# Low part of nu from two f16 tiles, its first factor made by ScalarE, in a new order of work

## The chip, the cores and the metric

The kernel runs on all 8 cores of one Trainium2 chip; each core takes 4 of the 32 images and no core waits for another. The metric is the device time of one execution in microseconds (us), that of the slowest core. TensorE (PE) multiplies matrices, VectorE (DVE), ScalarE (ACT) and GpSimd (POOL) work elementwise, and SyncE (SP) only issues DMAs. ACT issues DMAs too, in its own order of instructions.

## The reference

Two blocks follow each other: an attention block with a depthwise convolution and an MLP (L0), and a block with a factorisation of non-negative matrices by convolution, then a token MLP (L1). What the change touches is the factorisation, 25 iterations of this:

```python
def step(h, _):
    recon = conv2d(h, wt, HEADS)            # 3x3, 6 groups of 16 channels
    nu = x / jnp.maximum(recon, EPS)
    h = h * conv2d(nu, wp, HEADS)
    h = h / jnp.maximum(h.sum(axis=1, keepdims=True), EPS)
    return (h, None)
h, _ = lax.scan(step, h, None, length=ITERS)   # ITERS = 25
```

Behind it, `x + h` goes into a layer norm and the token MLP; that x is the result of the first block.

## The kernel before

**Stages.** Three functions run one after the other: `attention_block`, `nnmf` (the factorisation) and `token_mlp`. The change is in `nnmf`, and in one count of `token_mlp`.

**Lanes, rounds, units.** The 4 images of a core are two lanes of two images. A *round* is one iteration of one lane; the lanes take turns, so that there are 2 x 25 = 50 rounds, and round i+2 continues the lane of round i. A round has three *units* p = 0, 1, 2 of two channel groups each. Every f32 tile that TensorE multiplies is held as a high f16 part and a low f16 part (d = 0, 1), so that two f16 products stand for one of higher precision.

**One unit's way through a round.** In the order of the data, with the functions' names:

- `recon_mm` (L455, matmuls at L468 and L469; PE): the reconstruction into PSUM tile P1, 8 pairs of matmuls for the high part of h and 4 for the low one.
- `weigh` (L365, DVE, line L370): yw = max(recon, eps) / x, in effect the inverse of nu.
- `logarithm` (L316) and `nu_high` (L322), both ACT: yy = ln(yw), and the high part of nu, exp(-yy), into the f16 tile ns.
- `residual` (L377, DVE): yw = yw * nu_high, a value close to 1.
- `nu_low` (L383, DVE): the low part, (1 - yw) * nu_high, in one scalar_tensor_tensor that reads the f32 tile yw.
- `skew_nu_part` (DMA, issued by SP at L256 or by ACT at L336): copies half the partitions of ns, shifted, into nk. A unit needs 4 such copies: two parts d by two halves q.
- `corr_mm` (L475, L487 and L488; PE): the second convolution into P2, again 8 and 4 pairs.
- `update` (L386, line L395; L393 in a lane's first round; DVE): h = h * P2.
- For the whole round: `add` (L292, POOL) sums four groups of h, `sum_sofar` (L499) and `sum_up` (L507), both PE, make the channel sum from that and from unit 2, `clamp_sum`, `invert_sum`, `widen_inverse` (L400, L406, L413; DVE) invert it, and `spread_inverse` (L517, PE) spreads it. `keep_warm` (L448) issues matmuls whose result nobody reads, 7 of them ahead of the spread's wait.
- `normalise` (L419, DVE): h times that inverse.
- `split` (L329, ACT) makes h's high f16 part in hs; `low` makes its low part, on DVE (L426) for unit 1 and on POOL (L299) for units 0 and 2.
- `skew_h_part` (SP L263, ACT L343): 4 shifted copies per unit from hs to hk, which `recon_mm` of round i+2 waits for.

**What sets the order.** Every engine executes in order, and its order within a step is written out by hand in a function `step(b)`, one for each engine; `at(b, n)` means "for round b - n". So one step holds pieces of up to three rounds. Semaphore waits (`need`) stand in the functions. A matmul group of unit n waits until the unit two before it has left the same half of PSUM: `recon_mm` for `weighed`, `corr_mm` for `h_raw`. A DMA that waits holds back all that is queued behind it on its engine. TensorE's step before:

```python
recon_mm(pe, at(b, 0), 0, 0); corr_mm(pe, at(b, 1), 1, 1); recon_mm(pe, at(b, 0), 0, 1)
recon_mm(pe, at(b, 0), 1, 0); recon_mm(pe, at(b, 0), 1, 1); corr_mm(pe, at(b, 1), 2, 1)
recon_mm(pe, at(b, 0), 2, 0); sum_sofar(pe, at(b, 1)); recon_mm(pe, at(b, 0), 2, 1); sum_up(pe, at(b, 1))
spread_inverse(pe, at(b, 1), 7); corr_mm(pe, at(b, 0), 0, 0); corr_mm(pe, at(b, 0), 0, 1)
corr_mm(pe, at(b, 0), 1, 0); corr_mm(pe, at(b, 0), 2, 0)
```

**Loads beside the rounds.** At its start SP loads xs (x for `weigh`, L245), one DMA of 918 KB for each lane, and the first `weigh` waits for both. In steps 6 to 9 SP also reloads x2 for the token MLP (`load_x2`, L250), one DMA of 384 KB for each image.

## Time and profile before

| | us |
|---|---|
| time before, median of 3 runs | 1108.24 (1099.95 to 1113.74) |
| the profiled execution, its own time | 1104.1 |
| span of its slowest core (core 7) | 1102.3 |
| spans of the 8 cores | 1082.6 to 1102.3 |
| attention block, core 7 | 0 to 287 |
| factorisation, first to last `weigh`, core 7 | 298.3 to 1002.5 |

The span runs from the first to the last instruction of a core; 1.8 us of the execution's own time lie around it. All durations below are of core 7. "Idle before" is time in which an engine had nothing to execute, and the releaser is what it waited for last.

### The profile page before, as it was taken

What the parts mean: (1) busy time and instruction counts of PE and PEld (TensorE: products, weight loads), DVE (VectorE), ACT (ScalarE), POOL (GpSimd) and SP (SyncE); (2) the same over time, 40 slices, a digit from 0 to 9 for tenths busy, and PEclk for the clock granted to TensorE, in tenths of its full rate; (3) what the DMA queues carried; (4) which work ended last, traced back from release to release, by engine and by line L of the source; (5) the groups of instructions that cost most, each with busy time, mean ns of one, the idle gap of its engine ahead of it and who ended that gap; (6) DMA issues with size and microseconds to landing.
All of it is one profiled execution on the core that took longest, in us unless ns stands there. A gap on an engine that the chain in (4) does not pass through costs nothing.

```text
span 1102.3 us, 24909 instructions; the slowest of 8 cores (1082.6 to 1102.3 us)
## 1 busy us (share of the span) xinstructions
PE 936.5 (85%) x9601; PEld 669.1 (61%) x9601; DVE 846.3 (77%) x1409; ACT 454.9 (41%) x685; POOL 383.9 (35%) x396
## 2 busy tenths in 40 slices
...
GB/s 54 23 58 65 8 51 8 38 55 14 109 105 136 131 147 123 120 131 136 131 140 135 112 127 133 128 131 131 126 129 133 135 102 95 130 130 135 62 15 43
DMA packets 124340, 107.83 MB, mean 98 GB/s; under 512 B 38169, under 2 KB 119865, under 8 KB 124226
## 3 DMA queue, kind: packets, MB, share of 16 engines
...
q10 hardware_dynamic: 47040, 43.59, 12.0%
...
## 4 chain that ended last, share of the span: by engine, by line
PE 53%; DVE 26%; DMA 7%; issue 6%; ACT 3%; POOL 2%; ACTq 1%; SPq 0%; DVEq 0%; POOLq 0%
PE nn_P L468 10%; PE nn_P L469 9%; PE at_PC L1299 7%; PE nn_P L487 6%; DVE lo_hf L419 5%; PE nn_PS L507 4%; DMA nn_hk<-nn_hs 3%; DVE nn_ns L383 3%; PE nn_PS L517 3%; DVE lo_hf L395 2%; PE nn_PS L499 2%; DVE nn_yw L370 2%; DMA nn_nk<-nn_ns 2%; PE nn_P L488 2%; PE at_PL L1311 2%
## 5 line engine op out<-in xcount | busy, mean ns | idle before, releaser
L299 POOL TENSOR_TENSOR nn_hs<-lo_hf,nn_hs 128x512 f16<-128x512 f32 x96 | 123.8, 1289 | 445.1 <-ACT nn_hs L329 445.1
L487 PE MATMUL nn_P<-nn_nk,ho_stage 128*64 128x256 f16 x1800 | 235.7, 276 | 39.5 <-DVE lo_hf L395 17.4
L468 PE MATMUL nn_P<-nn_hs,fw_w 128*64 128x256 f16 x1728 | 237.3, 276 | 31.7 <-DMA nn_hk<-nn_hs 14.0
L469 PE MATMUL nn_P<-nn_hk,fw_w 128*64 128x288 f16 x1728 | 258.3, 293 | 0.0
L488 PE MATMUL nn_P<-nn_ns,ho_stage 128*64 128x256 f16 x1800 | 238.7, 278 | 0.0
L487 PEld LDWEIGHTS nn_P<-nn_nk,ho_stage 128*64 128x64 f16 x1800 | 186.9, 110 | 70.1 <-issue 62.4
L316 ACT ACTIVATE nn_yy<-nn_yw 128x612 f32<-128x612 f32 x150 | 106.5, 710 | 258.9 <-DVE nn_yw L370 247.2
L468 PEld LDWEIGHTS nn_P<-nn_hs,fw_w 128*64 128x64 f16 x1728 | 171.7, 110 | 66.8 <-issue 60.5
L488 PEld LDWEIGHTS nn_P<-nn_ns,ho_stage 128*64 128x64 f16 x1800 | 186.8, 110 | 0.5 <-issue 0.2
L370 DVE SCALAR_TENSOR_TENSOR nn_yw<-nn_P,nn_xs 128x612 f32<-128x612 f32 x150 | 118.6, 791 | 75.3 <-PE nn_P L469 65.3
L469 PEld LDWEIGHTS nn_P<-nn_hk,fw_w 128*64 128x64 f16 x1728 | 174.1, 111 | 1.0
L329 ACT ACTIVATE nn_hs<-lo_hf 128x512 f16<-128x512 f32 x144 | 90.8, 630 | 152.0 <-DVE lo_hf L419 115.5
L383 DVE SCALAR_TENSOR_TENSOR nn_ns<-nn_yw,nn_ns 128x612 f16<-128x612 f32 x150 | 122.9, 819 | 1.8
L395 DVE TENSOR_TENSOR lo_hf<-nn_P,lo_hf 128x512 f32<-128x512 f32 x144 | 98.7, 685 | 32.7 <-PE nn_P L488 32.7
L377 DVE TENSOR_TENSOR nn_yw<-nn_yw,nn_ns 128x612 f32<-128x612 f32 x150 | 118.2, 788 | 0.8 <-ACT nn_ns L322 0.8
L419 DVE TENSOR_TENSOR lo_hf<-lo_hf,nn_PS 128x512 f32<-128x512 f32 x150 | 102.0, 681 | 12.5 <-PE nn_PS L517 12.5
L322 ACT ACTIVATE nn_ns<-nn_yy 128x612 f16<-128x612 f32 x150 | 107.0, 713 | 4.8
L292 POOL TENSOR_TENSOR nn_acc<-nn_acc,lo_hf 128x256 f32<-128x256 f32 x100 | 72.6, 726 | 19.5 <-DVE lo_hf L393 2.8
L507 PEld LDWEIGHTS nn_PS<-ho_blk,lo_hf 128*128 128x128 f32 x400 | 52.5, 205 | 11.9 <-issue 11.9
L507 PE MATMUL nn_PS<-ho_blk,lo_hf 128*128 128x8 f32 x400 | 57.0, 269 | 0.0
L292 POOL TENSOR_TENSOR nn_acc<-lo_hf 128x256 f32<-128x256 f32 x50 | 39.0, 780 | 50.0 <-DVE lo_hf L393 42.5
L1299 PE MATMUL at_PC<-at_xq,at_w1T 128*128 128x512 f16 x216 | 56.2, 379 | 0.0
...
## 6 DMA issues: line engine op xcount, KB each, us to landing
nn_nk<-nn_ns ACTq DMA_DIRECT2D x300, 76.5 KB, 2.4
nn_nk<-nn_ns SPq DMA_DIRECT2D x300, 72.2 KB, 2.0
nn_hk<-nn_hs SPq DMA_DIRECT2D x288, 72.0 KB, 2.1
nn_hk<-nn_hs ACTq DMA_DIRECT2D x288, 68.0 KB, 2.3
...
nn_xs<-xn_scratch SPq DMA_DIRECT2D x2, 918.0 KB, 8.1
at_x<-in_x SPq DMA_DIRECT2D x4, 384.0 KB, 4.0
...
```

What stands on the lines that cost most here:

```text
L299: e.tensor_tensor(hs[lane(i)][:, part(p, 1), 0:A_COLS], hf[lane(i)][:, unit(p), :], hs[lane(i)][:, part(p, 0), 0:A_COLS], ALU.subtract).th ...
L370: e.scalar_tensor_tensor(yw[lane(i)][p][:, :, :], recon_of(i, p), EPS * H_SCALE * W_SCALE, xs[lane(i)][:, unit(p), :], ALU.max, ALU.mult). ...
L377: e.tensor_tensor(y, y, ns[lane(i)][:, part(p, 0), :], ALU.mult).then_inc(nu_back, 1)
L383: e.scalar_tensor_tensor(ns[lane(i)][:, part(p, 1), :], yw[lane(i)][p][:, :, :], 1.0, ns[lane(i)][:, part(p, 0), :], ALU.subtract, ALU.mul ...
L395: e.tensor_tensor(h, fresh, h, ALU.mult).then_inc(h_raw, 1)
L419: e.tensor_tensor(h, h, SPREAD.unsqueeze(1).broadcast_to((128, 2, A_COLS)), ALU.mult).then_inc(h_norm, 1)
L468: e.matmul(out[LOWER, 1:BC, rows_of(a)], w1[:, wp, a, g, LOWER], straight, start=new, stop=False, skip_group_check=True)
L469: mm = e.matmul(out[UPPER, :, rows_of(a)], w1[:, wp, a, g, UPPER], skewed, start=new, stop=False, skip_group_check=True)
L487: e.matmul(out[LOWER, :], w2[:, wp, a, g, LOWER], blocks(nk)[:, 0:AC, rows_of(a)], start=new, stop=False, skip_group_check=True)
L488: mm = e.matmul(out[UPPER, :], w2[:, wp, a, g, UPPER], blocks(ns)[:, 1:BC, rows_of(a)], start=new, stop=False, skip_group_check=True)
L507: mm = e.matmul(SUMS[:, PIXELS * t:PIXELS * t + PIXELS], hf[lane(i)][:, g, 128 * t:128 * t + 128], blk[:, :], start=False, stop=g == 5, sk ...
L1299: mm = e.matmul(PC[u % 2][:, :], w1T[wp_][0:rows, c, tile, :], t_[q][dp][0:rows, 16 * h + dy:16 * h + dy + 16, dx:dx + HW], start=k == 0, ...
```

## The change

**The low part of nu.** A new ACT function `nu_rest` computes r16 = 1 - yw as an f16 tile (an activation Identity with scale -1 and a bias tile of ones), and `nu_low` on DVE becomes a tensor_tensor whose two inputs and output are all f16. There are three r16 tiles, one for each unit, shared by both lanes; `nu_rest` of a unit therefore also waits for the `nu_low` of the round before.

**Who does what.** `low` is done by DVE for units 0 and 2 and by POOL for unit 1. ACT issues 6 instead of 12 copies in a round, SP 18 instead of 12.

**The order** of every engine's step is new. On TensorE `corr_mm` of unit 1 is now wholly in its own round's step and unit 2 wholly in the next one; `sum_up` stands ahead of `recon_mm` of unit 2, and the spread between its two parts. The warm-up matmuls are 5 ahead of `sum_up`'s wait for h and 6 ahead of the first `corr_mm`, instead of 7 ahead of the spread.

**Loads.** xs comes in 6 DMAs, one for each lane and unit, and each first `weigh` waits only for its own. x2 comes in 16 pieces of 96 KB, one for each step from 8 to 23.

```diff
@@ nnmf, tiles @@
+        r16 = [sb(f"r16{p}", [128, 2, B_COLS], F16) for p in range(UNITS3)]
+        one_c = sb("one_c", [128, 1])
@@ SP @@
-                sp.dma_start(xs[c][:, :, :], x_dram[c].rearrange("g p n -> p g n")).then_inc(x_loaded, 16)
+                for p in range(UNITS3):
+                    sp.dma_start(xs[c][:, unit(p), :], x_dram[c, unit(p)].rearrange("g p n -> p g n")).then_inc(part_copied[0][c][p], 16)
...
-            def load_x2(e, m):
-                e.dma_start(lo.xt[m][:, :], x2_dram[m]).then_inc(lo.x_loaded[m], 16)
+            X2_PIECES, X2_FIRST = 4, 8
+            def load_x2(e, n):
+                m, part_ = divmod(n, X2_PIECES)
+                cols = slice(PIX // X2_PIECES * part_, PIX // X2_PIECES * (part_ + 1))
+                e.dma_start(lo.xt[m][:, cols], x2_dram[m][:, cols]).then_inc(lo.x_loaded[m], 16)
...
-                skew_nu_part(sp, at(b, 0), 0, 1, 0); skew_nu_part(sp, at(b, 0), 2, 0, 0); skew_h_part(sp, at(b, 1), 0, 0, 0)
...
+                skew_h_part(sp, at(b, 2), 1, 1, 0); skew_nu_part(sp, at(b, 1), 2, 0, 1); skew_nu_part(sp, at(b, 1), 2, 0, 0)
+                skew_nu_part(sp, at(b, 1), 2, 1, 0); skew_h_part(sp, at(b, 2), 2, 0, 0); skew_h_part(sp, at(b, 2), 2, 0, 1)
+                skew_nu_part(sp, at(b, 0), 0, 0, 1); skew_h_part(sp, at(b, 2), 2, 1, 0); skew_h_part(sp, at(b, 2), 2, 1, 1)
+                skew_nu_part(sp, at(b, 0), 1, 0, 0); skew_nu_part(sp, at(b, 0), 0, 1, 0); skew_nu_part(sp, at(b, 0), 0, 0, 0)
+                skew_nu_part(sp, at(b, 0), 1, 1, 0); skew_h_part(sp, at(b, 1), 0, 0, 0); skew_h_part(sp, at(b, 1), 0, 0, 1)
+                skew_h_part(sp, at(b, 1), 0, 1, 0); skew_h_part(sp, at(b, 1), 0, 1, 1); skew_h_part(sp, at(b, 1), 1, 0, 0)
@@ ACT @@
+            def nu_rest(e, i, p):
+                need(e, nu_back, 3 * i + p + 1)
+                need(e, nu_lo, 3 * (i - 1) + p + 1)
+                e.activation(r16[p][:, :, :], yw[lane(i)][p][:, :, :], ACT.Identity, scale=-1.0, bias=one_c[:, :]).then_inc(nu_rest_, 1)
...
+                nu_rest(act, at(b, 1), 2); split(act, at(b, 2), 2); skew_nu_part(act, at(b, 1), 2, 1, 1)
+                logarithm(act, at(b, 0), 0); nu_high(act, at(b, 0), 0); logarithm(act, at(b, 0), 1); nu_high(act, at(b, 0), 1)
+                nu_rest(act, at(b, 0), 0); nu_rest(act, at(b, 0), 1); skew_nu_part(act, at(b, 0), 0, 1, 1)
+                skew_nu_part(act, at(b, 0), 1, 0, 1); skew_nu_part(act, at(b, 0), 1, 1, 1); split(act, at(b, 1), 0)
+                split(act, at(b, 1), 1); logarithm(act, at(b, 0), 2); nu_high(act, at(b, 0), 2)
+                skew_h_part(act, at(b, 1), 1, 0, 1); skew_h_part(act, at(b, 1), 1, 1, 1)
@@ DVE @@
             def nu_low(e, i, p):
-                need(e, nu_back, 3 * i + p + 1)
-                e.scalar_tensor_tensor(ns[lane(i)][:, part(p, 1), :], yw[lane(i)][p][:, :, :], 1.0, ns[lane(i)][:, part(p, 0), :],
-                                       ALU.subtract, ALU.mult, reverse0=True).then_inc(nu_lo, 1)
+                need(e, nu_rest_, 3 * i + p + 1)
+                e.tensor_tensor(ns[lane(i)][:, part(p, 1), :], r16[p][:, :, :], ns[lane(i)][:, part(p, 0), :], ALU.mult).then_inc(nu_lo, 1)
@@ PE @@
+                    keep_warm(e, P2[:, (3 * i + p) % 2, 0:A_COLS], warm)
...
-            def sum_up(e, i):
+            def sum_up(e, i, warm=0):
+                need(e, h_norm, 3 * i)
+                keep_warm(e, PS[:, 1, 256:512], warm)
                 need(e, h_raw, 3 * i + 3)
...
-                spread_inverse(pe, at(b, 1), 7); corr_mm(pe, at(b, 0), 0, 0); corr_mm(pe, at(b, 0), 0, 1)
+                sum_up(pe, at(b, 1), 5); recon_mm(pe, at(b, 0), 2, 0); spread_inverse(pe, at(b, 1)); recon_mm(pe, at(b, 0), 2, 1)
+                corr_mm(pe, at(b, 0), 0, 0, 6); corr_mm(pe, at(b, 0), 0, 1); corr_mm(pe, at(b, 0), 1, 0)
```

**TensorE, between the channel sum and its spread.** The place is the middle of the factorisation. `nn_PS` is the PSUM tile of the sum and of its spread, `nn_sx` the widened inverse, `lo_hf` is h, `ho_start_s` feeds the warm-up matmuls, `fw_w` and `ho_stage` are the weights. Before:

```order
L469 MATMUL nn_P<-nn_hk,fw_w 64x9x32
L507 MATMUL nn_PS<-ho_blk,lo_hf 128x8 x4
L448 MATMUL nn_PS<-ho_start_s,fw_w 128x256 x7
L517 MATMUL nn_PS<-ho_ident,nn_sx 128x128 x2
L487 MATMUL nn_P<-nn_nk,ho_stage 64x256
```

Now, up to the first matmuls of `recon_mm` of unit 2, of which 16 stand there ahead of the spread:

```order
L502 MATMUL nn_P<-nn_ns,ho_stage 64x256
L513 MATMUL nn_PS<-ho_blk,nn_acc 128x8 x2
L461 MATMUL nn_PS<-ho_start_s,fw_w 128x256 x5
L523 MATMUL nn_PS<-ho_blk,lo_hf 128x8 x4
L481 MATMUL nn_P<-nn_hs,fw_w 64x8x32
L482 MATMUL nn_P<-nn_hk,fw_w 64x9x32
L481 MATMUL nn_P<-nn_hs,fw_w 64x8x32
```

And the rows at which these 16 end:

```order
L481 MATMUL nn_P<-nn_hs,fw_w 64x8x32
L482 MATMUL nn_P<-nn_hk,fw_w 64x9x32
L532 MATMUL nn_PS<-ho_ident,nn_sx 128x128 x2
L481 MATMUL nn_P<-nn_hs,fw_w 64x8x32
L482 MATMUL nn_P<-nn_hk,fw_w 64x9x32
```

Before, only the 7 warm-up matmuls stand between the sum and its spread; now `recon_mm` of unit 2, high part, stands there, and the warm-up matmuls (now L461) have moved ahead of the sum.

**DVE, from the widened inverse to the next round's first `weigh`.** The digits behind the names are the tile's lane (and unit, for yw). Before:

```order
L413 COPY nn_sx<-nn_si 128x256
L377 TENSOR_TENSOR nn_yw01<-nn_yw01,nn_ns0 128x612
L419 TENSOR_TENSOR lo_hf1<-lo_hf1,nn_PS 128x512
L383 SCALAR_TENSOR_TENSOR nn_ns0<-nn_yw01,nn_ns0 128x612
L419 TENSOR_TENSOR lo_hf1<-lo_hf1,nn_PS 128x512
L395 TENSOR_TENSOR lo_hf0<-nn_P2,lo_hf0 128x512
L419 TENSOR_TENSOR lo_hf1<-lo_hf1,nn_PS 128x512
L377 TENSOR_TENSOR nn_yw02<-nn_yw02,nn_ns0 128x612
L426 TENSOR_TENSOR nn_hs1<-lo_hf1,nn_hs1 128x2x256
L383 SCALAR_TENSOR_TENSOR nn_ns0<-nn_yw02,nn_ns0 128x612
L395 TENSOR_TENSOR lo_hf0<-nn_P2,lo_hf0 128x512
L370 SCALAR_TENSOR_TENSOR nn_yw10<-nn_P11,nn_xs1 128x612
```

Now:

```order
L426 COPY nn_sx<-nn_si 128x256
L397 TENSOR_TENSOR nn_ns0<-nn_r161,nn_ns0 128x612
L432 TENSOR_TENSOR lo_hf1<-lo_hf1,nn_PS 128x512 x2
L384 SCALAR_TENSOR_TENSOR nn_yw02<-nn_P10,nn_xs0 128x612
L439 TENSOR_TENSOR nn_hs1<-lo_hf1,nn_hs1 128x2x256
L408 TENSOR_TENSOR lo_hf0<-nn_P2,lo_hf0 128x512
L391 TENSOR_TENSOR nn_yw02<-nn_yw02,nn_ns0 128x612
L432 TENSOR_TENSOR lo_hf1<-lo_hf1,nn_PS 128x512
L408 TENSOR_TENSOR lo_hf0<-nn_P2,lo_hf0 128x512
L397 TENSOR_TENSOR nn_ns0<-nn_r162,nn_ns0 128x612
L384 SCALAR_TENSOR_TENSOR nn_yw10<-nn_P11,nn_xs1 128x612
```

`weigh` of unit 2 (nn_yw02) has moved behind the spread, `low` of unit 0 follows it, and `normalise` of unit 2 (the single L432) stands behind `residual` of unit 2.

## Rows read from the trace of the kernel before

**Rows 1.** The page's head and busy time by engine:

```profile
span 1102.3 us, 24909 instructions; the slowest of 8 cores (1082.6 to 1102.3 us)
...
PE 936.5 (85%) x9601; PEld 669.1 (61%) x9601; DVE 846.3 (77%) x1409; ACT 454.9 (41%) x685; POOL 383.9 (35%) x396
```

**Rows 2.** Windows, core 7: stretch, length, busy per engine, clock, DMA share, GB/s:

```profile
384.20:399.00 14.80, 12.51 (x169) 10.34 (x168) 11.64 (x20) 6.21 (x10) 4.84 (x5) 1.00 0.54 143
399.00:417.80 18.80, 15.30 (x169) 12.59 (x167) 11.77 (x19) 7.06 (x11) 4.83 (x5) 0.83 0.48 131
...
433.60:450.90 17.30, 14.10 (x169) 11.59 (x168) 11.79 (x20) 6.32 (x10) 4.82 (x5) 0.90 0.53 143
...
464.44:599.75 135.31, 124.37 (x1672) 103.36 (x1671) 117.18 (x190) 61.04 (x91) 46.59 (x50) 1.00 0.48 134
```

**Rows 3.** Timeline of TensorE, one round; start, duration, line, tiles, [idle before]:

```profile
506.08 0.68 PE L517 MATMUL nn_PS<-ho_ident,nn_sx 128*128 128x128 f32 x4 [0.19 <-DVE nn_sx L413]
506.69 0.30 PE L487 MATMUL nn_P<-nn_nk,ho_stage 128*64 128x256 f16 x1
...
508.80 0.27 PE L488 MATMUL nn_P<-nn_ns,ho_stage 128*64 128x256 f16 x1
509.53 0.27 PE L487 MATMUL nn_P<-nn_nk,ho_stage 128*64 128x256 f16 x1 [0.47 <-DVE lo_hf L395]
...
510.87 0.27 PE L468 MATMUL nn_P<-nn_hs,fw_w 128*64 128x256 f16 x1 [0.27 <-DMA nn_hk<-nn_hs]
...
513.08 0.27 PE L468 MATMUL nn_P<-nn_hs,fw_w 128*64 128x256 f16 x1
...
514.45 0.38 PE L487 MATMUL nn_P<-nn_nk,ho_stage 128*64 128x256 f16 x2
...
517.56 1.06 PE L507 MATMUL nn_PS<-ho_blk,lo_hf 128*128 128x8 f32 x8
...
519.59 0.35 PE L517 MATMUL nn_PS<-ho_ident,nn_sx 128*128 128x128 f32 x1 [0.19 <-DVE nn_sx L413]
```

**Rows 4.** Timeline of DVE, the same round:

```profile
504.15 0.80 DVE L370 SCALAR_TENSOR_TENSOR nn_yw<-nn_P,nn_xs 128x612 f32<-128x612 f32 x1
505.14 0.17 DVE L400 TENSOR_SCALAR nn_sc<-nn_PS 128x16 f32<-128x16 f32 x1 [0.19 <-PE nn_PS L507]
...
506.80 0.69 DVE L419 TENSOR_TENSOR lo_hf<-lo_hf,nn_PS 128x512 f32<-128x512 f32 x1 [0.16 <-PE nn_PS L517]
507.40 0.79 DVE L383 SCALAR_TENSOR_TENSOR nn_ns<-nn_yw,nn_ns 128x612 f16<-128x612 f32 x1
508.11 0.68 DVE L419 TENSOR_TENSOR lo_hf<-lo_hf,nn_PS 128x512 f32<-128x512 f32 x1
508.70 0.68 DVE L395 TENSOR_TENSOR lo_hf<-nn_P,lo_hf 128x512 f32<-128x512 f32 x1
```

**Rows 5.** Timeline of ACT, the same round (ACTq: ACT issuing a DMA):

```profile
504.98 0.71 ACT L316 ACTIVATE nn_yy<-nn_yw 128x612 f32<-128x612 f32 x1 [1.54 <-DVE nn_yw L370]
505.73 0.71 ACT L322 ACTIVATE nn_ns<-nn_yy 128x612 f16<-128x612 f32 x1
506.47 0.49 ACTq L336 DMA_DIRECT2D nn_nk<-nn_ns  x1
```

**Rows 6.** The line L256: SP's copies of nu, durations of an issue:

```profile
L256 SPq DMA_DIRECT2D nn_nk<-nn_ns x300: 461/462/2104, 300.7 to 1010.0; - x150
```

**Rows 7.** The page's DMA issues: KB each, us from issue to landing:

```profile
nn_nk<-nn_ns SPq DMA_DIRECT2D x300, 72.2 KB, 2.0
...
nn_xs<-xn_scratch SPq DMA_DIRECT2D x2, 918.0 KB, 8.1
...
lo_xt<-x_scratch SPq DMA_DIRECT2D x4, 384.0 KB, 4.4
```

**Rows 8.** Timeline of DVE, first weigh, and an earlier 288-element tensor_tensor:

```profile
286.15 0.45 DVE L79 TENSOR_TENSOR mw_w<-mw_w2r,mw_w 128x288 f16<-128x288 f32 x1
...
298.28 1.50 DVE L370 SCALAR_TENSOR_TENSOR nn_yw<-nn_P,nn_xs 128x612 f32<-128x612 f32 x2 [9.23 <-DMA nn_xs<-xn_scratch]
```

More of the change, by code:

```diff
@@ L302, in step @@
             def step(b):
-                low(pool, at(b, 2), 2); add(pool, at(b, 1), 1); add(pool, at(b, 1), 2); add(pool, at(b, 1), 3)
-                low(pool, at(b, 1), 0)
+                add(pool, at(b, 1), 1); add(pool, at(b, 1), 2); add(pool, at(b, 1), 3); low(pool, at(b, 1), 1)
             for b in range(SLOTS + DEPTH):
```

52 lines of the change are left out of this document (21 added, 31 removed).

## The prediction

> **What bounds the kernel now.** I read the busy shares first. TensorE is busy 85% of the span and DVE 77% [rows 1]. The windows then say where the time lies: ten rounds at full clock take 135.31 us, 13.53 us each, and in one of them TensorE is busy 12.43 and DVE 11.72 us [rows 2]. So no engine is full. The 50 rounds are some 700 of the 1102 us, and a tenth of a microsecond in a round is worth 5 us.
>
> TensorE's timeline shows where a round's own waits are [rows 3]. Between the start of the channel sum (517.56) and that of its spread (519.59) lie 2.03 us. The sum itself takes 1.06. The rest is DVE's clamp, reciprocal and widening, and only warm-up matmuls fill it. The second wait stands ahead of unit 2's `corr_mm` (509.53). It waits for `update` of unit 0, which DVE starts at 508.70 because three operations stand ahead of it [rows 4]. The busy 12.43 us of a round contain 7 warm-up matmuls, so TensorE's real work is less still.
>
> The windows also show four slow rounds, 384.20 to 450.90: 66.7 us instead of 54.1, one of them at a granted clock of 0.83 [rows 2]. In these SP loads x2, 384 KB at once, 4.4 us to landing where a copy of nu takes 2.0 [rows 7]. And the first `weigh` waits 9.23 us for xs [rows 8].
>
> **What the change does to a round.** I lay out one new round from the rows, with 0 at the start of `weigh` of unit 0. The steps between two starts are: a 612-element DVE operation 0.71 and a 512-element one 0.60 (507.40 to 508.11 to 508.70 [rows 4]); `weigh` to logarithm 0.83 (504.15 [rows 4] to 504.98 [rows 5]); one activation to the next 0.75 and its result to a DMA issue 0.74 [rows 5]; a DMA issue 0.5 [rows 6]; issue to landing 2.0 on SP's queue [rows 7]; 20 pairs of the second convolution 2.2, so 0.11 a pair, and 12 pairs of the first 1.37, 0.46 for its low part alone (513.08 to 514.45); `update`'s start to the matmul that it lets go 0.83 (508.70 to 509.53 [rows 3, 4]).
>
> The new `nu_low` is in no row, as no DVE row has two f16 inputs. From above it costs what it costs now, 0.79 long and 0.71 to the next (L383 [rows 4]). From below I take the tensor_tensor of 288 elements, 0.45 us [rows 8], as what half of 612 elements would take if f16 went two at a time; that is 0.39 to the next. I take the lower value because the inputs are half as many bytes as those of L383, and keep both ends. The Trainium skill (VectorE: DVE Perf Modes, "The perf-mode tier table") gives a tensor_tensor on 16-bit tiles in SBUF twice the rate of one on f32; no run here shows it yet. A `nu_rest` is priced as the activations of the same 612 elements, 0.71 [rows 5].
>
> *Loop one, nu.* DVE: `weigh` 0 at 0, `low` 2 at 0.71, `weigh` 1 when its matmuls are done, 1.65. ACT: logarithm 0 at 0.83, exp 0 at 1.58, logarithm 1 at 2.5, exp 1 at 3.25, `nu_rest` 0 at 4.0. `nu_low` 0 runs from 4.75 to 5.15. Now SP's queue: it holds the copy of the high part, q = 0, behind that of the low part, so it is issued at 5.7 and lands at 7.75, and `corr_mm` 0 starts at about 7.9. Before, that copy left straight behind the exponential. From there 24 pairs (2.6), a gap at the change of convolution, and 12 pairs plus their drain (1.9) lead to the next `weigh` 0. The gap is 0.35: now unit 2's 8 pairs, begun at 509.53, would end at 510.4, and the first convolution begins at 510.87 behind a DMA [rows 3]. That makes 12.7 to 12.8.
>
> *Loop two, the sum.* Unit 2's `corr_mm` ends about 3.0 behind `weigh` 0, and `sum_sofar` and five warm-up matmuls cover the 0.83 that `update` takes. The sum runs at 4.0 to 5.0, the clamp starts at 5.1, just behind `nu_low` 0. `recon_mm` of unit 2 (0.95) fills TensorE while DVE inverts, the spread starts at 6.1, `normalise` 0 at 6.8, `weigh` 2 at 8.0, `low` 0 from 8.7 to 9.4. SP issues its two copies at 9.45 and 9.95, the second lands at 12.0, and `recon_mm` 0, low part, starts at 12.15, `weigh` 0 at 12.85.
>
> *Loop three, DVE.* exp 2 ends at 10.4, and behind `weigh` 2 come `residual` 2, `normalise` 2, `update` 1, `nu_low` 2: 0.71 + 0.60 + 0.60 + 0.39 lead to `weigh` 0 at 12.7.
>
> Three chains of different engines end within 0.2 us of each other, and any of them may be late in a given round, so the mean lies above the longest. I add 0.15 for that and take 13.0 for a round: **0.53 less, times 48 rounds, 25 us.**
>
> What covers what: the extra activation work (3 x 0.75 a round) takes the place of six DMA issues (6 x 0.5) that leave ACT, which has room as it is busy 6.1 of 13.5 us [rows 2]. Behind the new waits on ACT stand, for units 0 and 1, three copies and the two splits, which `low` and the logarithm of unit 2 wait for; for unit 2, the split of unit 2 and the next logarithm 0, which it would delay only if `residual` 2 came 1.3 us late. SP gets 18 issues, 9 to 10 us of 13; behind `low` 0 stand two copies of unit 0, two of unit 1's and then both of nu 2, six issues at 0.5, so nu 2's high part lands at 9.45 + 2.5 + 2.05 = 14.0. `corr_mm` 2 wants it at 14.3, when the 12 pairs of unit 1 are through behind the next `weigh` 0. That cover is 0.3 us thick. Moving one `low` from POOL to DVE costs DVE 0.60; with the three shorter `nu_low` (3 x 0.32) DVE still gains 0.36. The four added warm-up matmuls (0.5 us) stand ahead of waits of about their length, and cost nothing unless these waits vanish.
>
> **The loads.** xs: the first `weigh` needs only 306 of 1836 KB. All of it landed in 11 us, so 306 KB take 1.9 plus the 2.0 that a small copy takes: it starts near 291.5 instead of 298.28, **6.5 us saved**; bounds 0 (if the pieces share the engines evenly and all end together) and 7.2. x2: the four slow rounds cost 12.6 us. A quarter-size piece costs a quarter of the 2.4 us by which a full load lands later than a copy, 0.6, in 16 rounds, if nothing hides it (9.6 us), and nothing if slack does. I take 5.6: **7 us saved**; bounds 3 and 12.6. At the end of the factorisation nothing overlaps, so three `nu_rest` with their hops lengthen the last two rounds: 1 us lost.
>
> A rule that speaks against the new queue order is in the Trainium skill (DMA: Bandwidth & Descriptors, "Rules for kernel authors"): two transfers to disjoint halves of the partitions share the same DMA engines and serialise, and dealing DMAs over SP and ACT only saves issue time. By it nothing is lost in transfer by moving six copies to SP, only their issue time, which the walk above counts.
>
> **Sum.** 1104.1 (the profiled execution) - 25.4 - 6.5 - 7 + 1 = 1066.2. The median of the runs shown, 1108.24, lies 4 us above the profiled execution; I forecast between the two bases, **1068**.
>
> **The rivals.**
>
> *The f16 product runs at the old rate.* Then `nu_low` 0 ends 0.3 later and loops one and three are 0.3 longer: round 13.27 on average, total 1104.1 - 12.5 - 12.5 = 1079. For it: no row with such inputs. Against it: the cost of the DVE rows follows their element count, with no other term that f16 would leave in place. Chance 0.12.
>
> *SP's queue takes over.* If an issue takes 0.6 instead of 0.5, as the longest issue of 2.1 us says that some do [rows 6], the six issues ahead of unit 2's copy make `corr_mm` 2 late by 0.2 to 0.4, and with it `update` 2, the sum, `low` 0 and so the queue again: a loop of its own of 13.2 to 13.5. Total 1104 less 1 to 16 for the rounds and 12.5 for the loads and the end: 1076 to 1090. For it: 18 issues and a cover of 0.3 us. Against: most issues are at the minimum of 0.46. Chance 0.2.
>
> *Slower: the detour of unit 0's copies starves TensorE.* `corr_mm` 0 now waits for exp, residual, activation, product, two issues and a landing. Where copies land in 3.5 instead of 2.0 us (a full x2 load takes 4.4 [rows 7]), TensorE idles 1.5 us more per round just behind the spread, and may then fall from 2.4 to 1.2 GHz, as it did in the rounds of 0.83 to 0.90 [rows 2], which took 3.8 to 5.3 us more than others. It decides if the copies' usual landing rises above about 3 us, which 18 copies on one queue could bring. Rounds then average 14.2: 1104 + 32 - 12.5 = 1124. Before, the same wait had the high part's early copy as slack. Against it: the DMA engines are busy at 0.48 only. Chance 0.08.
>
> **How the numbers follow.** The forecast's own case (round 12.7 to 13.15) has 0.6 and gives, with the loads' bounds, 1050 to 1078. With the rate rival and the queue rival the range reaches to 1090; below, a round of 12.7 with the loads' best bounds gives 1104 - 40 - 19 = 1045. Range 1046 to 1092. A measurement can tell about 2% here, 22 us, so faster means below 1086. Forecast's case, rate rival and two thirds of the queue rival are faster, reduced a little for a walk in which every cover is thin: faster 0.78, within 2% 0.14, slower 0.08.
>
> **What would show it.** In the new profile: rounds (clamp to clamp) of 12.8 to 13.1 at clock 1.00; `nu_low` rows of 0.45 to 0.5 us; a spread that no longer waits for the widened inverse; `corr_mm` 0 waiting for a DMA behind its warm-up matmuls; `recon_mm` 0, low part, waiting for a copy of h; the first `weigh` near 291.5; no round above 15 us in steps 8 to 23. The forecast is wrong if rounds stay above 13.4, if `corr_mm` 2 waits for SP's copy by more than 0.3, or if the granted clock falls more often than before.

## The result, and the profile of the changed kernel

The changed kernel takes 1123.01 us (median of 4 runs, 1122.22 to 1123.85), beside 1105.59 us of the kernel before (1099.95 to 1113.74): ratio 1.0119, interval 1.0069 to 1.0169. The forecast of 1068, "faster", is wrong, and 1123 lies outside its range. Ratios and intervals, here and below, come from the runs in the faster of two states that the chip shows, and the times given are medians of all runs. The profiled execution of the changed kernel took 1122.22 us, and its slowest core is core 2. The page's head, the busy shares and the chain that ended last, by engine and by line:

```profile
span 1120.5 us, 25575 instructions; the slowest of 8 cores (1099.9 to 1120.5 us)
...
PE 931.3 (83%) x9801; PEld 674.2 (60%) x9801; DVE 837.2 (75%) x1458; ACT 566.1 (51%) x835; POOL 370.2 (33%) x348
...
PE 29%; SPq 13%; DMA 11%; DVE 8%; issue 6%; ACT 5%; POOL 2%; ACTq 1%; POOLq 0%; DVEq 0%
SPq L269 10%; DMA nn_nk<-nn_ns 7%; PE nn_P L501 6%; PE nn_P L481 4%; PE nn_P L482 4%; PE nn_PS L523 3%; DMA nn_hk<-nn_hs 3%; PE nn_PS L532 3%; DVE lo_hf L432 3%; DVE nn_yw L384 2%; PE nn_PS L461 2%; PE nn_PS L513 2%; PE nn_P L502 2%; SPq L262 2%; ACT nn_hs L343 2%
```

The same line by engine in the page of the kernel before:

```profile
PE 53%; DVE 26%; DMA 7%; issue 6%; ACT 3%; POOL 2%; ACTq 1%; SPq 0%; DVEq 0%; POOLq 0%
```

The span is 18.2 us above that of [rows 1], and all of it is in the rounds. Measured on DVE from the first clamp to the last, they take 721.5 us (312.53 to 1034.00) where they took 700.9 (315.48 to 1016.38); the start is 3.0 us shorter and the rest 0.6 longer. The median round went from 13.64 to 14.55 us. TensorE, DVE and POOL are less busy (ACT, which now makes r16, is more), and SP's issues (SPq) and landings (DMA) make up 24% of the chain where they made up 7%. In 33 of the 49 intervals between clamps the chain holds more than 2 us of SP's issues; before, in none.

49 rounds at 0.91 us more would be 45 us. The total grew by 20.6 only: the kernel before has nine long rounds at a granted clock of 0.83 to 0.92 (three of the four in [rows 2] and six later ones), the changed kernel two at 0.90, and beyond 49 medians the rounds of the one add up to 32.7 us, those of the other to 8.7. The forecast has no term for the six later ones.

The windows that answer to the tenth-round window of [rows 2] have lost matmul time at full clock, so the clock isn't the cause (columns as in [rows 2]; over the whole span the cores' mean clock is even higher, 0.956 to 0.964 where it was 0.939 to 0.958):

```profile
700.00:840.00 140.00, 122.03 (x1654) 102.52 (x1654) 111.55 (x192) 79.53 (x116) 44.51 (x40) 1.00 0.51 125
464.00:600.00 136.00, 115.45 (x1529) 96.28 (x1526) 105.19 (x181) 75.25 (x109) 40.88 (x37) 0.99 0.50 125
```

The page's groups (busy, mean ns | idle before, releaser) say for what TensorE waits, and what the new product costs. The first row is of the kernel before:

```profile
L468 PE MATMUL nn_P<-nn_hs,fw_w 128*64 128x256 f16 x1728 | 237.3, 276 | 31.7 <-DMA nn_hk<-nn_hs 14.0
...
L481 PE MATMUL nn_P<-nn_hs,fw_w 128*64 128x256 f16 x1728 | 226.7, 273 | 50.7 <-DMA nn_hk<-nn_hs 43.6
L501 PE MATMUL nn_P<-nn_nk,ho_stage 128*64 128x256 f16 x1800 | 222.0, 276 | 46.3 <-DMA nn_nk<-nn_ns 21.0
...
L307 POOL TENSOR_TENSOR nn_hs<-lo_hf,nn_hs 128x512 f16<-128x512 f32 x48 | 74.7, 1556 | 435.3 <-ACT nn_hs L343 435.3
...
L337 ACT ACTIVATE nn_r<-nn_yw,nn_one_c 128x612 f16<-128x612 f32 x150 | 120.0, 800 | 92.8 <-DVE nn_yw L391 92.8
...
L300 POOL TENSOR_TENSOR nn_acc<-lo_hf 128x256 f32<-128x256 f32 x50 | 64.8, 1296 | 63.8 <-DVE lo_hf L406 39.8
L397 DVE TENSOR_TENSOR nn_ns<-nn_r,nn_ns 128x612 f16<-128x612 f16 x150 | 74.1, 494 | 2.7 <-ACT nn_r L337 2.3
```

64.6 us of waits for copies of h and nu, 1.3 us a round; for h it was 14.0 in the kernel before, and in the round of [rows 3] such a wait is 0.27. What holds the copies back is seen in the chain of waits, here over one round and the end of the one before (start, duration, what; the rows of 0.04 us between two issues are left out):

```profile
716.33 0.59 SPq L269
716.97 0.60 SPq L269
717.61 1.78 SPq L269
719.44 0.60 SPq L269
720.08 0.59 SPq L269
720.72 0.60 SPq L262
721.36 2.29 DMA nn_nk<-nn_ns
...
723.90 0.27 PE nn_P L501
...
725.40 0.54 PE nn_PS L513 x4
725.94 0.56 PE nn_PS L461 x5
726.50 0.80 PE nn_PS L523 x8
...
728.40 0.66 PE nn_PS L532 x4
...
729.69 0.68 DVE lo_hf L432
730.37 0.70 DVE nn_yw L384
731.07 0.61 DVE nn_hs L439
731.70 2.01 SPq L269
733.76 0.61 SPq L269
734.41 0.59 SPq L269
735.05 0.59 SPq L269
735.69 0.70 SPq L262
736.43 2.04 DMA nn_nk<-nn_ns
...
738.72 0.27 PE nn_P L501
```

This is the loop of the forecast's SP rival: copy of nu's unit 2, `corr_mm` 2, sum (L513, warm-up, L523), spread (L532), `normalise`, `weigh` 2, `low` 0 (L439), and SP's queue again. From the first low-part copy of h's unit 0 (716.97, 731.70) to the landing of nu's unit 2 SP issues six copies; the sixth starts where the DMA row starts. The forecast gave this stretch 4.55 us (2.5 and 2.05). Here it takes 6.7 and 6.8: issues that stand back to back start 0.64 us apart, and in each of the two one is long, 1.78 and 2.01. Over all 48 such stretches of the trace it takes 5.2 to 8.0 us and 6.36 in the mean, 4.05 to the start of the sixth issue and 2.31 for the landing.

On TensorE the first of these rounds waits three times for SP's copies (timeline; [idle before <-releaser]):

```profile
716.16 0.27 PE L501 MATMUL nn_P<-nn_nk,ho_stage 128*64 128x256 f16 x1 [0.56 <-DMA nn_nk<-nn_ns]
720.32 0.27 PE L481 MATMUL nn_P<-nn_hs,fw_w 128*64 128x256 f16 x1 [1.34 <-DMA nn_hk<-nn_hs]
723.90 0.27 PE L501 MATMUL nn_P<-nn_nk,ho_stage 128*64 128x256 f16 x1 [0.45 <-DMA nn_nk<-nn_ns]
```

L262 and L269, SP's copies of nu and h, each with its landings, beside [rows 6]:

```profile
L262 SPq DMA_DIRECT2D nn_nk<-nn_ns x400: 461/595/1802, 294.0 to 1028.5; - x134
...
DMA to landing us min/median/max: 1.9/2.1/4.5
...
L269 SPq DMA_DIRECT2D nn_hk<-nn_hs x480: 461/595/2027, 315.6 to 1017.8; - x160
...
DMA to landing us min/median/max: 1.9/2.1/4.1
```

The median issue is 595 ns where it was 462 [rows 6]. Over the steady rounds (330 to 990 us) I counted SP's issues in both traces: before 556 with a mean of 0.545 us, after 822 with 0.638; over 1 us are 28 and 51 of them, so 5 to 6% in either kernel. The landings' median is as before, but 13% of SP's copies now take over 3 us to land where 3% did.

In the 16 rounds in which SP also loads a piece of x2, that issue stands in the same run. They take 15.09 us in the mean, the others 14.54: 0.5 us each, some 8 us in all.

At the start the first `weigh` has its piece of xs early, and the second waits once more (timeline of DVE; [rows 8]):

```profile
291.60 0.80 DVE L384 SCALAR_TENSOR_TENSOR nn_yw<-nn_P,nn_xs 128x612 f32<-128x612 f32 x1 [3.29 <-DMA nn_xs<-xn_scratch]
293.87 0.80 DVE L384 SCALAR_TENSOR_TENSOR nn_yw<-nn_P,nn_xs 128x612 f32<-128x612 f32 x1 [1.48 <-DMA nn_xs<-xn_scratch]
```

### The profile page after: what moved, and what is told of

It reads as the page before. It is cut to its first block, busy times and chain, and to the rows that moved or that the text cites. A ratio compares the mean times of both kernels' runs of the same rounds, so it can differ in the third digit from the quotient of the medians.

```text
span 1120.5 us, 25575 instructions; the slowest of 8 cores (1099.9 to 1120.5 us)
## 1 busy us (share of the span) xinstructions
PE 931.3 (83%) x9801; PEld 674.2 (60%) x9801; DVE 837.2 (75%) x1458; ACT 566.1 (51%) x835; POOL 370.2 (33%) x348
## 4 chain that ended last, share of the span: by engine, by line
PE 29%; SPq 13%; DMA 11%; DVE 8%; issue 6%; ACT 5%; POOL 2%; ACTq 1%; POOLq 0%; DVEq 0%
SPq L269 10%; DMA nn_nk<-nn_ns 7%; PE nn_P L501 6%; PE nn_P L481 4%; PE nn_P L482 4%; PE nn_PS L523 3%; DMA nn_hk<-nn_hs 3%; PE nn_PS L532 3%; DVE lo_hf L432 3%; DVE nn_yw L384 2%; PE nn_PS L461 2%; PE nn_PS L513 2%; PE nn_P L502 2%; SPq L262 2%; ACT nn_hs L343 2%
## 5 line engine op out<-in xcount | busy, mean ns | idle before, releaser
L481 PE MATMUL nn_P<-nn_hs,fw_w 128*64 128x256 f16 x1728 | 226.7, 273 | 50.7 <-DMA nn_hk<-nn_hs 43.6
L501 PE MATMUL nn_P<-nn_nk,ho_stage 128*64 128x256 f16 x1800 | 222.0, 276 | 46.3 <-DMA nn_nk<-nn_ns 21.0
L482 PE MATMUL nn_P<-nn_hk,fw_w 128*64 128x288 f16 x1728 | 248.6, 289 | 1.0 <-issue 0.9
L502 PE MATMUL nn_P<-nn_ns,ho_stage 128*64 128x256 f16 x1800 | 223.7, 277 | 5.2 <-issue 5.2
L307 POOL TENSOR_TENSOR nn_hs<-lo_hf,nn_hs 128x512 f16<-128x512 f32 x48 | 74.7, 1556 | 435.3 <-ACT nn_hs L343 435.3
L337 ACT ACTIVATE nn_r<-nn_yw,nn_one_c 128x612 f16<-128x612 f32 x150 | 120.0, 800 | 92.8 <-DVE nn_yw L391 92.8
L432 DVE TENSOR_TENSOR lo_hf<-lo_hf,nn_PS 128x512 f32<-128x512 f32 x150 | 98.2, 683 | 31.0 <-PE nn_PS L532 31.0
L391 DVE TENSOR_TENSOR nn_yw<-nn_yw,nn_ns 128x612 f32<-128x612 f32 x150 | 118.5, 790 | 3.0 <-ACT nn_ns L330 1.4
L330 ACT ACTIVATE nn_ns<-nn_yy 128x612 f16<-128x612 f32 x150 | 107.0, 713 | 4.8
L300 POOL TENSOR_TENSOR nn_acc<-nn_acc,lo_hf 128x256 f32<-128x256 f32 x100 | 83.1, 831 | 45.4 <-DVE lo_hf L408 35.9
L300 POOL TENSOR_TENSOR nn_acc<-lo_hf 128x256 f32<-128x256 f32 x50 | 64.8, 1296 | 63.8 <-DVE lo_hf L406 39.8
L397 DVE TENSOR_TENSOR nn_ns<-nn_r,nn_ns 128x612 f16<-128x612 f16 x150 | 74.1, 494 | 2.7 <-ACT nn_r L337 2.3
L439 DVE TENSOR_TENSOR nn_hs<-lo_hf,nn_hs 128x512 f16<-128x512 f32 x96 | 68.9, 718 | 0.0
```

The source lines that it names most:

```text
L300: e.tensor_tensor(a[:, :], (a[:, :] if g > 1 else h[:, 0, :]), h[:, g, :], ALU.add).then_inc(summed, 1)
L337: e.activation(r16[p][:, :, :], yw[lane(i)][p][:, :, :], ACT.Identity, scale=-1.0, bias=one_c[:, :]).then_inc(nu_rest_, 1)
L391: e.tensor_tensor(y, y, ns[lane(i)][:, part(p, 0), :], ALU.mult).then_inc(nu_back, 1)
L432: e.tensor_tensor(h, h, SPREAD.unsqueeze(1).broadcast_to((128, 2, A_COLS)), ALU.mult).then_inc(h_norm, 1)
L481: e.matmul(out[LOWER, 1:BC, rows_of(a)], w1[:, wp, a, g, LOWER], straight, start=new, stop=False, skip_group_check=True)
L482: mm = e.matmul(out[UPPER, :, rows_of(a)], w1[:, wp, a, g, UPPER], skewed, start=new, stop=False, skip_group_check=True)
```

## The experiments

Ratios are to the kernel before, in brackets their 95% intervals. Each group of experiments ran on another chip with the kernel before beside it, at 1095 to 1108 us there, so compare ratios and not times. A percentage by which two experiments differ is the difference or quotient of their ratios, and is uncertain by 0.5 to 1. In the diffs calls that moved stand alone, on the queue or engine that the words name.

**1. Two copies back on ScalarE's queue** (the changed kernel, SP 16 issues, ACT 8).

```diff
-sp:  skew_h_part(sp, at(b, 1), 0, 0, 1); skew_h_part(sp, at(b, 1), 0, 1, 1)
+act: skew_h_part(act, at(b, 1), 0, 0, 1) behind split 1; skew_h_part(act, at(b, 1), 0, 1, 1) behind nu_high 2
```

> Changed kernel, but the two copies of the second half of h's unit 0 are issued by ACT (one behind the split of unit 1, one behind the exponential of unit 2) instead of SP: 16 on SP, 8 on ACT. Queue theory (SP's back-to-back issues at 0.64 us each, with one of 1.2 to 2.0 us in a burst, stand between low 0 and the copies of nu 2 and bound the round): two issues less in the loop, rounds 14.4 -> 13.1 to 13.6, total 1065 to 1090. Detour theory (nu_rest and the later nu copies of unit 0 bound it): that path is untouched, total 1113 to 1125. Transfer theory (the copies themselves are slower): untouched too, 1113 to 1125.

Measured: 1090.99 us, 0.9892 [0.985, 0.9935], median round 14.03. Two issues fewer on SP are worth 2.3%. The share of SP's issues in the chain falls from 13% to 2%; over 2 us of them stand in 5 intervals instead of 33. The stretch from `low` 0's copy to the landing of nu's unit 2, now five issues, takes 5.41 us in the mean instead of 6.36.

**2. The new order with the old low part** (no `nu_rest`, `nu_low` as before).

```diff
-nu_rest(act, at(b, 1), 2); nu_rest(act, at(b, 0), 0); nu_rest(act, at(b, 0), 1)
-need(e, nu_rest_, 3 * i + p + 1); e.tensor_tensor(..., r16[p], ns[...], ALU.mult)
+need(e, nu_back, 3 * i + p + 1); e.scalar_tensor_tensor(..., yw[...], 1.0, ns[...], ALU.subtract, ALU.mult, reverse0=True)
```

> Changed kernel with the low part of nu made as before, by one DVE operation on the f32 tile, no nu_rest on ACT; order, dealing and loads are the new ones. Queue theory: DVE 0.32 us per product slower, ACT shorter, but SP's queue bounds the round either way: within 10 us of the changed kernel, 1113 to 1130. Detour theory: the hop over ACT is gone, 0.5 us or more off each round, 1095 or less.

Measured: 1121.26, 1.0183 [1.012, 1.0246]. The two-factor product isn't what makes the changed kernel slow.

**3. The old order with 18 issues on SP** (the kernel before; the six copies of h, q = 1, each behind its q = 0 copy on SP).

```diff
-act: skew_h_part(act, ..., 1) for units 0, 1, 2, both parts
+sp:  skew_h_part(sp, ..., 1) for units 0, 1, 2, both parts
```

> Kernel before (order, low part, loads as they were) with only the dealing changed: the six second-half copies of h move from ACT to SP, each behind its first half, so SP issues 18 and ACT 6. Queue theory: copies of h and nu leave up to 0.64 us later per issue ahead of them, SP's queue is some 12 of 13.5 us full, and rounds grow by 0.3 to 1.0: 1120 to 1155. Other theories: 18 against 12 issues cost nothing, 1095 to 1112.

Measured: 1208.93, 1.0956 [1.0854, 1.1058], median round 16.21. The new dealing alone costs the old order 9.6%, more than the queue theory's 1120 to 1155: the new order takes most of that back. The page's row of the matmul that reads h:

```profile
L468 PE MATMUL nn_P<-nn_hs,fw_w 128*64 128x256 f16 x1728 | 241.5, 276 | 112.0 <-DMA nn_hk<-nn_hs 85.0
```

**4. Nu 2's copies first** (the changed kernel; on SP the two high-part copies of `nu` unit 2 ahead of the copies of `h` unit 1).

```diff
-sp: skew_nu_part(sp, at(b, 1), 2, 0, 1); skew_nu_part(sp, at(b, 1), 2, 0, 0)   behind skew_h_part(sp, at(b, 2), 1, 1, 0)
+sp: skew_nu_part(sp, at(b, 0), 2, 0, 1); skew_nu_part(sp, at(b, 0), 2, 0, 0)   ahead of skew_h_part(sp, at(b, 1), 1, 0, 0)
```

> Changed kernel with SP's two copies of nu's unit 2, high part, issued ahead of the two of h's unit 1 instead of behind them; 18 issues as before. Queue theory: the loop from low 0 to corr_mm 2 is two issues (1.28 us) shorter, while recon_mm 1 gets its copies 1.28 later, where the walk has 0.8 of slack: rounds 0.2 to 0.8 shorter, 1080 to 1112. If it is the number of issues and not their order that binds (SP full): 1113 to 1125. Detour theory: 1113 to 1125.

Measured: 1145.97, 1.0408 [1.0354, 1.0463]. This is slower than any of the expectations had it. The wait moved to h, whose copies of unit 1 now stand behind nu's, and is longer there:

```profile
L481 PE MATMUL nn_P<-nn_hs,fw_w 128*64 128x256 f16 x1728 | 228.1, 274 | 108.4 <-DMA nn_hk<-nn_hs 92.2
```

**5. 14 issues on SP, 10 on ACT** (experiment 1, and h of unit 2, q = 1, on ACT).

```diff
-sp:  skew_h_part(sp, at(b, 2), 2, 0, 1); skew_h_part(sp, at(b, 2), 2, 1, 1)
+act: skew_h_part(act, at(b, 2), 2, 0, 1) behind skew_nu_part 2; skew_h_part(act, at(b, 2), 2, 1, 1) behind nu_high 0
```

> As e1, and two more of SP's copies (second half of h's unit 2) on ACT, one behind the first copies of the step and one behind exp 0: 14 on SP, 10 on ACT. If SP's queue is still what bounds e1 (rounds 14.0): 13.4 to 13.7, total 1060 to 1080. If ACT, which then has 12 activations and 10 issues in a round, is the next bound: no gain or a loss, 1088 to 1110.

Measured: 1101.9, 1.0006 [0.9963, 1.0048], 1.1% worse than experiment 1. ACT has no room for them where they stand: between 464 and 830 us DVE waits 13.7 us for exp's result (`nn_ns` L330), and ACT stands idle 16.8 us ahead of L337 without a wait for another engine, which I read as its own issues.

**6. Four copies left out.** From the second turn on the q = 1 copies of h, units 0 and 2, are not made, so part of the skewed h is stale (SP 14, ACT 6).

```diff
-if not last(i):
+if not last(i) and not (q == 1 and p != 1 and not first(i)):
```

> Changed kernel that leaves out, from a lane's second turn on, four of SP's 18 copies in a round (the second half of h's units 0 and 2, high and low part), so recon_mm reads old values there; ACT keeps its 6. Queue theory: SP has 14 issues, and the round falls to what the walk gave without a queue, 12.7 to 13.2: total 1045 to 1068. If something other than the number of issues holds the new order (the detour, DVE, POOL): above 1090.

Measured: 1081.49, 0.9791 [0.9735, 0.9847], median round 13.96. Neither expectation came out: with 14 issues the median round is about that of experiment 1, so the number of issues alone doesn't hold it there. Experiment 16 is this kernel with unit 0's high-part copy in its early place, and has 13.17. The chain of waits holds late landings, with no long issue ahead of them:

```profile
780.49 3.02 DMA nn_hk<-nn_hs
...
793.83 4.24 DMA nn_hk<-nn_hs
```

**7, 8, 10. The loads alone, in the kernel before**: x2 in quarters (7), xs by units (8), both (10).

```diff
-e.dma_start(lo.xt[m][:, :], x2_dram[m])
+e.dma_start(lo.xt[m][:, cols], x2_dram[m][:, cols])
-sp.dma_start(xs[c][:, :, :], ...)
+for p in range(UNITS3): sp.dma_start(xs[c][:, unit(p), :], ...)
```

> Kernel before with only x2 loaded in 16 pieces of 96 KB in steps 8 to 23. The prediction's term: the four slow rounds (12.6 us over) go, 16 rounds get up to 0.6 each: 3 to 12.6 us saved, 1091 to 1101. Rival: each piece costs as much as it saves, as its issue on SP delays the copies behind it: within 3 us of before, or slower.

> Kernel before with only xs loaded in six pieces and each first weigh waiting for its own. The prediction's term: first weigh near 291.5 instead of 298.3, 6.5 us saved in the total. Rival: the pieces share the DMA engines and land together, or the next rounds wait for the later pieces: first weigh at 295 or later, or the time given back in the first two rounds.

> Kernel before with both loads in pieces (e7 and e8 together): if their gains add up, 0.2% and 0.7%, 1091 to 1096, and better than e1's 1.1% only by chance. If one takes the other's place: 1096 to 1101.

Measured: x2 1098.9, 0.9978 [0.9941, 1.0016]; xs 1101.98, 0.9934 [0.9898, 0.9971]; both 1093.5, 0.9896 [0.9855, 0.9936]. The pieces of xs are worth some 7 us (3 to 11 by the interval), and the first `weigh` starts as early as in the changed kernel (experiment 8):

```profile
290.59 0.80 DVE L370 SCALAR_TENSOR_TENSOR nn_yw<-nn_P,nn_xs 128x612 f32<-128x612 f32 x1 [2.87 <-DMA nn_xs<-xn_scratch]
```

The pieces of x2 bring 0.2% alone and 0.4% beside the other, neither clear of noise: the median round stays, and the slow rounds are spread, not gone (16.5 to 18.3 us turn up at other steps).

**9. Experiment 1 with the old low part.** The edit is that of experiment 2.

> e1 (new order, 16 issues on SP and 8 on ACT) with the low part made as before, without nu_rest. If the detour over ACT costs rounds once SP's queue is relieved: 1070 to 1082 against e1's 1091. If DVE's 0.32 us per product is worth more than the hop: 1095 to 1105. If neither is on the path: within 4 us of e1.

Measured: 1106.64, 1.0005 [0.9968, 1.0041], against 0.9892 with the new product. So the product is worth 1.1% as soon as SP's queue is shorter, and nothing that can be measured while the queue bounds the round (experiment 2).

**11. Unit 0's high-part copy back in its early place** (experiment 1, and on SP the copy of nu unit 0, high part, q = 0 right behind that of q = 1, no longer behind the low part's).

```diff
 sp: skew_nu_part(sp, at(b, 0), 0, 0, 1); 
+    skew_nu_part(sp, at(b, 0), 0, 0, 0); 
     skew_h_part(sp, at(b, 2), 2, 1, 0); skew_h_part(sp, at(b, 2), 2, 1, 1)
     skew_nu_part(sp, at(b, 0), 1, 0, 0); skew_nu_part(sp, at(b, 0), 0, 1, 0); 
-    skew_nu_part(sp, at(b, 0), 0, 0, 0)
```

> e1 with SP's copy of the high part of nu's unit 0, q = 0, issued right behind its sibling and no longer behind the low part's copy. Detour theory: corr_mm 0 starts 0.5 us or more earlier, total 10 to 25 us less, 1066 to 1081. If the path of h (low 0, its copies, recon_mm 0) bounds e1: within 5 us of 1091.

Measured: 1079.12, 0.9783 [0.9709, 0.9856], the fastest kernel of this study that computes all of the reference. Its window shows TensorE busy 129.71 of 140 us, where the changed kernel has 122.03:

```profile
700.00:840.00 140.00, 129.71 (x1760) 109.75 (x1756) 122.19 (x206) 85.80 (x125) 44.30 (x41) 1.00 0.54 132
```

**12. `low` 0 ahead of `weigh` 2 on DVE** (experiment 1).

```diff
-weigh(dve, at(b, 0), 2); low(dve, at(b, 1), 0)
+low(dve, at(b, 1), 0); weigh(dve, at(b, 0), 2)
```

> e1 with DVE's low of unit 0 ahead of weigh 2 instead of behind it. If the late copies of h's unit 0 (landings of 3 to 4.5 us in the chain) bound e1: their slack grows by up to 0.7 us, total 5 to 20 us less, 1071 to 1086. If DVE's chain over weigh 2, exp 2 and residual 2 binds: 0.3 to 0.6 a round longer, 1100 to 1120.

Measured: 1114.51, 1.0085 [1.0038, 1.0132], 1.9% worse. The copies of h leave earlier, but unit 2's logarithm and exponential start later, and between 464 and 830 us `residual` waits 19.0 us for them, where it waits 1.3 in experiment 1.

**13. The early copy alone, still 18 issues on SP** (the changed kernel with the edit of experiment 11).

> Changed kernel with its 18 and 6 issues, and only the copy of nu's unit 0 issued early as in e11. If the order of SP's issues is the fault: at or below e1, 1075 to 1092. If their number is (SP's queue full): 1105 to 1125, and the early copy pays only where the queue has room.

Measured: 1090.53, 0.996 [0.9916, 1.0004]: 1.6% better than the changed kernel by the place of one copy, with all 18 issues still on SP. The number of issues gives 2.3% (experiment 1), both together 3.4% (experiment 11); whether they overlap is within the noise.

**14. No warm-up matmuls ahead of these waits** (experiment 11).

```diff
-sum_up(pe, at(b, 1), 5); corr_mm(pe, at(b, 0), 0, 0, 6)
+sum_up(pe, at(b, 1)); corr_mm(pe, at(b, 0), 0, 0)
```

> e11 without its 11 warm-up matmuls in a round. In e11's chain they stand with 1.3 us a round. If TensorE's order bounds e11 and the clock stays: rounds 13.4 -> 12.6 to 13.0, 1045 to 1062. If the clock falls without them: mean clock below 0.93 and no gain, 1075 or more. If other chains bind at 13.4: within 5 us of 1079.

Measured: 1082.25, 0.9839 [0.9775, 0.9902]. In experiment 11's chain of waits they take 0.56 and 0.76, 1.3 us a round, yet without them nothing is gained: the median round is 13.7 instead of 13.4, and the cores' mean granted clock is 0.937 to 0.956 instead of 0.948 to 0.968.

**15. 15 issues on SP, 9 on ACT** (experiment 11, the copy of nu's unit 2, high part, q = 1, moved).

```diff
-sp:  skew_nu_part(sp, at(b, 1), 2, 0, 1)
+act: skew_nu_part(act, at(b, 0), 2, 0, 1) behind nu_high 2
```

> e11 with one more copy (nu's unit 2, high part, q = 1) on ACT behind exp 2: 15 on SP, 9 on ACT. If SP's queue still costs: 5 to 15 us less, 1064 to 1074. If ACT is as full as SP (as in the 14 and 10 of e5, 11 us worse than e1): 1079 to 1092.

Measured: 1136.84, 1.0331 [1.025, 1.0412]. Apart from the last, no round is under 14.1 us. DVE's row of the product between 464 and 830 us, here and (second fence) in experiment 11, shows for whom it waits:

```profile
L398 DVE TENSOR_TENSOR nn_ns<-nn_r,nn_ns 128x612 f16<-128x612 f16 x72 | 38.2, 531 | 33.3 <-ACT nn_r L337 33.2
```

```profile
L398 DVE TENSOR_TENSOR nn_ns<-nn_r,nn_ns 128x612 f16<-128x612 f16 x81 | 46.5, 574 | 6.8 <-ACT nn_r L337 5.3
```

One copy more in ACT's queue makes `nu_rest` late by over 1 us in each round (33.2 us in 24 rounds). Why one issue costs more than the two of experiment 5 isn't settled.

**16. Experiment 11 with the four copies of experiment 6 left out** (the same part of the skewed h is stale; SP 14, ACT 6).

> e11 that leaves out, from a lane's second turn on, the second-half copies of h's units 0 and 2 (two on SP's and two on ACT's queue), so recon_mm reads old values there: 14 on SP, 6 on ACT. If the queues still set e11's rounds: 12.9 or less, 1050 to 1062. If TensorE with its warm-up does: rounds stay at 13.4 and only late ones go, 1065 to 1078.

Measured: 1055.81, 0.9615 [0.954, 0.969]. The median round is 13.17 us and the shortest ones are 12.7, as long as the forecast's walk (12.7 to 12.85), but in a kernel with fewer copies and with unit 0's copy elsewhere. In the 16 rounds with a piece of x2 the mean is 13.6, in the others 13.3. The window:

```profile
700.00:840.00 140.00, 134.61 (x1842) 115.83 (x1838) 124.36 (x216) 88.93 (x130) 49.63 (x42) 1.00 0.48 116
```

**17. The control: the kernel before with the same four copies left out** (they left from ACT's queue there).

> This is the kernel before with the same four copies of h left out as in e16_e11_copies_left_out (q = 1 of units 0 and 2, both parts, from the second turn on; they left from ScalarE's queue here), so part of the skewed h is stale. It is the control for that run, which gave 0.9615. Theory (the old order is bound by its own walk of engines, and only the new order has something to gain from a lighter queue): 0.985 to 1.0, rounds of 13.3 to 13.5, and the two best kernels with these copies left out stand 2 to 4% apart. Rival (leaving four copies out of any order brings it, and the new order is worth nothing by itself): 0.96 to 0.975, rounds of 13.0.

Measured: 1127.18, 1.0152 [1.008, 1.0224], median round 14.17 instead of 13.64. Both theories missed. POOL now works at the moment of DVE's L383 (timeline of POOL, then of DVE, slowest core):

```profile
742.99 1.59 POOL L299 TENSOR_TENSOR nn_hs<-lo_hf,nn_hs 128x512 f16<-128x512 f32 x1 [1.33 <-ACT nn_hs L329]
744.54 1.28 POOL L292 TENSOR_TENSOR nn_acc<-lo_hf 128x256 f32<-128x256 f32 x1
```

```profile
743.47 1.75 DVE L383 SCALAR_TENSOR_TENSOR nn_ns<-nn_yw,nn_ns 128x612 f16<-128x612 f32 x1
```

This happens once in every round: of the 76 L383 between 464 and 830 us 26 take 1.75 us, all with POOL at work beside them, and 50 take 0.79, with a mean of 1.12; in the kernel before the mean is 0.80 (0.79 in [rows 4]). The 0.95 us are more than the 0.5 by which the round grew. POOL's other `low` of that round, with DVE at operations that read one input from PSUM, takes 1.17 us, this one 1.59. Why POOL comes at that moment is not shown; the split that it waits for has fewer issues of ACT around it. So the control doesn't show what a lighter queue is worth to the old order by itself. It does show that leaving copies out is no gain as such: experiment 16's 12.7 us are those of the new order.

## Why the prediction was wrong

**The step that failed: a DMA issue at 0.5 us, and a cover of 0.3 us built on it.** The issue is 0.64 when another stands in front of it, and one in 16 to 20 takes 1 to 2 us. The six issues with a landing that the walk put at 4.55 us took 6.36 in the mean, 1.55 of the difference in the issues and 0.26 in the landing. That is 1.8 us more against 0.3 us of cover, and the median round is 1.55 above the forecast's 13.0. It is this run of issues that binds, not the sum: 18 issues with a mean of 0.638 fill 11.5 us of the round, and SP is idle for the other 3. [Rows 6] had the fault in sight: a median at the minimum says how long an issue takes when the queue is empty, and 12 issues of 0.545 fill under half of a round of 13.5. Experiments 1, 3 and 6 move the time with the number of issues on SP (18 on the old order +9.6%, 16 instead of 18 on the new one -2.3%, 14 -3.3%).

**Right mechanism, wrong price: the rival of SP's queue.** It named the loop (unit 2's copy, `corr_mm` 2, `update` 2, sum, `low` 0, queue) at its place. With 0.6 for an issue and nothing for the long ones it gave 13.2 to 13.5 us a round; the median is 14.55.

**The detour of unit 0's copy, held too cheap.** The walk let `corr_mm` 0 start at 7.9 and found no loss, though the copy no longer left behind the exponential. It is worth 1.6% (experiment 13), and 1.8% beside 14 issues (experiments 6 and 16). The rival that named it, with 0.08, put its condition wrong: neither the landings' median (2.1 us) rose, nor did the clock fall in the windows. That its 1124 is near the result is chance: neither of its two terms occurred.

**Landings at their median.** Even with few issues, copies of 3.0 to 4.2 us stand in the chain (experiment 6), and in the changed kernel 13% of SP's take over 3. Three chains that all end within 0.2 us of each other, as the walk had it, leave no place for them; the 0.15 that I added was too little. Experiment 16, with both cures, has a median of 13.17 over a shortest round of 12.7. I put this half microsecond down to late landings, long issues and the pieces of x2; it isn't split up.

**What held, and what was only mis-sized.** The product: 494 ns (median 470) at 612 elements, where L383 takes 802 and L391, on f32, 790. By the Trainium skill (VectorE: DVE Perf Modes, "The perf-mode tier table") a tensor_tensor on 16-bit tiles runs at twice the rate; the trace agrees as far as 0.47 against 0.79 goes. The forecast's reason for it was off: L383 reads one f32 and one f16 tile, so the input bytes fall by a third and not by half. The product is worth 1.1% once SP has 16 issues (experiments 1 and 9), and nothing that can be measured with 18 (experiment 2). `nu_rest` takes 0.80 where 0.71 was priced, and beside 6 copies ACT has room for it. That warm-up matmuls cost nothing holds by experiment 14, on experiment 11's kernel. Rounds as short as the walk's occur (experiment 16), but not in the kernel that it walked through, so its loops were not confirmed one by one.

The loads: the first `weigh` came at 291.60 on the slowest core (forecast 291.5, from 298.28), but these are two different cores. In the mean of the 8 cores it went from 296.1 to 292.1, 4.0 us, and only 1.4 of them reach the first clamp (313.6 to 312.2). In experiment 8 it is 5.1 and 3.8; why the changed kernel keeps less isn't shown. x2 in pieces was mis-sized: 7 us forecast, 2 to 4 measured (0.2 to 0.4%), not told apart from zero. The 16 rounds with a piece take 0.5 us more each, some 8 us in all, where the forecast took 5.6 off the 12.6 to be gained.

The Trainium skill's rule that dealing DMAs over SP and ACT only saves issue time (DMA: Bandwidth & Descriptors, "Rules for kernel authors") leaves issue time as all there is to lose. The trace agrees, since median landings stayed at 2.0 to 2.5 us on either queue. The forecast counted that issue time, but at 0.5 us each, and here it was the bound.

**Open.** What makes 5 to 6% of the issues take 1 to 2 us; why experiment 15 has a floor of 14.1; and the old order with a lighter queue but without the collision wasn't tried.
